# A two-layer graph network: edge features split in the message layer ahead, whole-block VectorE operations, 32-node ranges, and b2 written into the banks

## What was changed

- The 64 edge features of layer 1 are now loaded, split into high and low part and stored to a DRAM buffer (`eparts`) while layer 0 runs, by SP, ScalarE and GpSimd. Layer 1 loads both parts as one 128-row tile (high on rows 0 to 63, low on rows 64 to 127). Its two matmul passes become high weights on both parts and low weights on both parts.
- GpSimd in layer 1 only gathers.
- VectorE in layer 1 makes the gate sum, the first rest and the low part each as one operation of 1024 columns in place of two of 512, in a new order; the low part now includes the tile that GpSimd made.
- WIN, the range of nodes of a block's one-hot matmul, is 32 in place of 64.
- b2 is written into banks 4 and 5 by ScalarE (`seed`) ahead of each block, and the b2 matmul pass goes.

```diff
-WIN = 64
+WIN = 32
@@ SP, during layer 0
+            def load_attr(b, half, q):
+                if at_least(b, 2):
+                    sp.wait_ge(e_lo, b - 1)
+                w = tiles_of(b) * P // 2
+                for h in range(2):
+                    sp.dma_start(er[h * DE:(h + 1) * DE, q, 0:w], eaT[:, bass.ds(b * BLK + h * w, w)]).then_inc(e_loaded[q], 16)
+            def store_attr(b, half, q):
+                sp.wait_ge(e_lo, b + 1)
+                w = tiles_of(b) * P // 2
+                for h in range(2):
+                    sp.dma_start(eparts[:, :, bass.ds(b * BLK + h * w, w)].rearrange("n f e -> f n e"),
+                                 ex[h * DE:(h + 1) * DE, q, :, 0:w].bitcast(F32)).then_inc(e_stored[q], 16)
@@ SP, layer 1: load1
-                sp.dma_start(raw[0:DE, q, 0, 0:tiles_of(b) * P], eaT[:, bass.ds(b * BLK, tiles_of(b) * P)]).then_inc(loaded[1][q], 16)
-                sp.dma_start(raw[DE:P, q, 0, 0:tiles_of(b) * P], eaT[:, bass.ds(b * BLK, tiles_of(b) * P)]).then_inc(loaded[1][q], 16)
+                sp.dma_start(xh[:, q, 0, 0:e].bitcast(F32), eparts.rearrange("n f e -> (n f) e")[:, bass.ds(b * BLK, e)]).then_inc(loaded[1][q], 16)
@@ GpSimd
+            def attr_lo(b, q):                       # layer 0, between gather and lo
+                pool.wait_ge(e_hi, b + 1)
+                w = tiles_of(b) * P // 2
+                nc.gpsimd.tensor_tensor(ex[:, q, 1, 0:w], er[:, q, 0:w], ex[:, q, 0, 0:w].bitcast(F32),
+                                        ALU.subtract).then_inc(e_lo, 1)
...
-                if inside(b - 2):
-                    part2_last(b - 2, q)
-                if not isinstance(b, int) or b + 1 < NBLK:
-                    lo(1, b + 1, 1 - q, 1)
@@ ScalarE
+            def seed(b, c):
+                if at_least(b, 1):
+                    act.wait_ge(L[1]["m_done"], 2 * (b - 1) + c + 1)
+                elif c == 0:
+                    act.wait_ge(opened, 1)
+                    act.wait_ge(s_b2, 32)
+                nc.scalar.activation(bank[4 + c][:, :].rearrange("p (t d) -> p t d", t=2), b2b[:, :, :], ACT.Copy).then_inc(L[1]["seeded"], 1)
...
-                if not isinstance(b, int) or b + 1 < NBLK:
-                    hi(1, b + 1, half + (q == 1), 1 - q, 1)
                 if inside(b - 1):
                     gates(b - 1, 1 - q)
+                    if inside(b):
+                        for c in range(pairs_of(b)):
+                            seed(b, c)
@@ PE: scatter, c_tile
-                pe.wait_ge(S["mp2_done"], 2 * b + pairs_of(b))
-                if k == 1:
-                    pe.wait_ge(S["mp2_pool"], b + 1)
+                pe.wait_ge(S["mp2_done"], 2 * b + pairs_of(b) if k == 0 else b + 1)
...
-                if t % 2 == 0 and at_least(b, 1):
-                    pe.wait_ge(L[1]["m_done"], 2 * (b - 1) + c + 1)
-                passes = [(ones_r[:, :], b2r[:, :])]
-                passes += [(v[:, q, k, t * P:(t + 1) * P], w2[w][:, k, :]) for k in range(KD) for v, w in ((hh, 0), (hh, 1), (hl, 0))]
+                if t % 2 == 0:
+                    pe.wait_ge(L[1]["seeded"], 2 * b + c + 1)
+                passes = [(v[:, q, k, t * P:(t + 1) * P], w2[w][:, k, :]) for k in range(KD) for v, w in ((hh, 0), (hh, 1), (hl, 0))]
@@ VectorE, layer 1: the order of a step
                     if inside(b):
                         rl(b, q, 0)
-                    if inside(b - 2) and pairs_of(b - 2) == 2:
-                        part2(1, b - 2, q, 1)
-                    if inside(b):
                         rl(b, q, 1)
-                        gate_sum(b, half, q, 0)
-                        if pairs_of(b) == 2:
-                            gate_sum(b, half, q, 1)
+                        gate_sum(b, half, q)
                     if inside(b - 1):
                         m1(b - 1, 1 - q, 0)
-                        if pairs_of(b - 1) == 2:
-                            m1(b - 1, 1 - q, 1)
-                        if not gen:
-                            one_hot(1, b - 1, 1 - q, gen)
-                        rest(1, b - 1, 1 - q, 0)
+                    if inside(b - 2):
+                        low1(b - 2, q)
+                    if inside(b - 1) and not gen:
+                        one_hot(1, b - 1, 1 - q, gen)
                     if inside(b - 3) and not gen:
                         add_window(1, b - 3, 1 - q, gen)
                     if inside(b - 1):
                         if pairs_of(b - 1) == 2:
-                            rest(1, b - 1, 1 - q, 1)
-                        part2(1, b - 1, 1 - q, 0)
+                            m1(b - 1, 1 - q, 1)
+                        rest1(b - 1, 1 - q)
```

More of the change, by code:

```diff
@@ L110, in gnn_two_layers @@
         ptab = nc.dram_tensor("ptab", [NODES, 2 * D], F32, kind="Internal").ap()
+        eparts = nc.dram_tensor("eparts", [2, DE, TILES * P], F32, kind="Internal").ap()
         we1_raw = sb("we1_raw", [P, KD, HID])
@@ L124, in gnn_two_layers @@
         wn2 = sb("wn2", [P, KH, D])
-        b2pad_raw = sb("b2pad_raw", [P, D])
-        b2hi = sb("b2hi", [P, D], F32R)
-        b2r = sb("b2r", [P, D], F32R)
+        b2b = sb("b2b", [P, 2, D])
         ones_r = sb("ones_r", [P, P], F32R)
@@ L171, in gnn_two_layers @@
         xl = sb("xl", [P, 2, KD, BLK], F32R)
+        er = sb("er", [P, 2, BLK // 2])
+        ex = sb("ex", [P, 2, 2, BLK // 2], F32R)
         hh = sb("hh", [P, 2, KH, BLK], F32R)
@@ L188, in gnn_two_layers @@
         onehot = sb("onehot", [P, 2, TPB, WIN], BF16)
-        bank = [ctx.enter_context(nc.psum_tensor(f"bank{i}", [P, 512], F32)) for i in range(8)]
+        low_banks = [ctx.enter_context(nc.psum_tensor(f"bank{i}", [P, 512], F32)) for i in range(2)]
+        u_banks = ctx.enter_context(nc.psum_tensor("u_banks", [P, 1024], F32))
+        high_banks = [ctx.enter_context(nc.psum_tensor(f"bank{i}", [P, 512], F32)) for i in range(4, 8)]
+        bank = low_banks + [u_banks[:, 0:512], u_banks[:, 512:1024]] + high_banks
         s_we1, s_we2, s_w2, s_wp = two("s_we1_"), sem("s_we2"), sem("s_w2"), sem("s_wp")
@@ L202, in gnn_two_layers @@
                "oh_done", "acc_done", "u_mm", "rh_done", "rl_done",
-               "gate_in", "gate_done", "mp2_pool", "summed", "all_summed")} for k in range(2)]
+               "gate_in", "gate_done", "seeded", "summed", "all_summed")} for k in range(2)]
+        e_loaded, e_stored, e_hi, e_lo = two("e_loaded"), two("e_stored"), sem("e_hi"), sem("e_lo")
         loaded = [two("loaded_l0_"), two("loaded_l1_")]
@@ L209, in gnn_two_layers @@
         lnstep, xbn2_done, x1b_done, shift_done = sem("lnstep"), sem("xbn2_done"), sem("x1b_done"), sem("shift_done")
-        b2z = sem("b2z")
+        opened = sem("opened")
         xt_mm, xt_done, p_mm, p_done, fin_mm = (sem(n) for n in (
@@ L234, in load0, with step0 @@
                 sp.dma_start(raw[:, q, :, 0:tiles_of(b) * P], efT[:, :, bass.ds(b * BLK, tiles_of(b) * P)]).then_inc(loaded[0][q], 16)
+            def load_attr(b, half, q):
[10 more added lines that the diff above has]
+                                 ex[h * DE:(h + 1) * DE, q, :, 0:w].bitcast(F32)).then_inc(e_stored[q], 16)
+            def step0(b, half, q):
+                if inside(b):
+                    load0(b, half, q)
+                if inside(b - 2):
+                    load_attr(b - 2, half - 1, q)
+                if inside(b - 4):
+                    store_attr(b - 4, half - 2, q)
             def load1(b, half, q):
                 if at_least(b, 2):
-                    sp.wait_ge(L[1]["lo_done"], b - 1)
-                else:
-                    sp.wait_ge(L[0]["lo_done"], NBLK)
-                sp.dma_start(raw[0:DE, q, 0, 0:tiles_of(b) * P], eaT[:, bass.ds(b * BLK, tiles_of(b) * P)]).then_inc(loaded[1][q], 16)
-                sp.dma_start(raw[DE:P, q, 0, 0:tiles_of(b) * P], eaT[:, bass.ds(b * BLK, tiles_of(b) * P)]).then_inc(loaded[1][q], 16)
+                    sp.wait_ge(L[1]["u_mm"], 2 * (b - 1))
+                    sp.wait_ge(L[1]["h_mm"], KD * (b - 1))
+                else:
+                    sp.wait_ge(L[0]["h_mm"], NBLK * KH)
+                e = tiles_of(b) * P
+                sp.dma_start(xh[:, q, 0, 0:e].bitcast(F32), eparts.rearrange("n f e -> (n f) e")[:, bass.ds(b * BLK, e)]).then_inc(loaded[1][q], 16)
             load0(0, 0, 0)
@@ L256, in _ @@
             load0(3, 1, 1)
+            load_attr(0, 0, 0)
+            load_attr(1, 0, 1)
             sp.dma_start(w2_raw[:, :, :], rows(W2, D)).then_inc(s_w2, 16)
@@ L260, in _ @@
                     sp.dma_start(wp_raw[h * DE:(h + 1) * DE, g * D:(g + 1) * D], w[D:D + DE, :]).then_inc(s_wp, 16)
-            sp.wait_ge(pool_const, 2)
-            for row in (0, 32):
-                sp.dma_start(b2pad_raw[row:row + 1, :], b2).then_inc(s_b2, 16)
+            for n in range(2):
+                sp.dma_start(b2b[:, n, :], b2.partition_broadcast(P)).then_inc(s_b2, 16)
             for g, w in enumerate((W1, Wg)):
@@ L273, in _ @@
```

(119 more changed lines are left out.)

43 lines of the change are left out of this document (12 added, 31 removed).

## What the kernel has to compute

```python
# layer 0
e   = relu(edge_attr_256 @ We1 + be1) @ We2 + be2          # 256 -> 512 -> 256
msg = relu(x[src] + e)
h   = segment_sum(msg, dst)                                # 625 x 256
x1  = layernorm(x + relu(((1+eps)*x + h) @ Wn1 + bn1) @ Wn2 + bn2)
# layer 1 (the message layer of the gates)
ei   = concat([x1[src], edge_attr_64])                     # 320 wide
core = relu(ei @ W1 + b1) @ W2 + b2
gate = sigmoid(ei @ Wg + bg)
agg  = segment_sum(gate * core, dst)
out  = layernorm(x1 + layernorm(agg + x1) * gamma + beta)
```

## The kernel as it stood

| | before |
|---|---|
| median of three runs | 882.84 us |
| the profiled execution | 883.08 us, span 881.3 us |
| busy share of the span: PE, DVE, ACT, POOL | 95%, 72%, 48%, 59% |
| 560 to 850 us, busy: PE, DVE, ACT, POOL | 279.48, 253.98, 107.28, 236.28 us |
| chain that ended last | PE 63%, POOL 19%, issue 11%, DMA 3% |

### Its profile

How to read it: one execution, slowest core, us unless ns; L and a number is a source line. 1 busy time by engine, 2 the same in 40 slices (tenths; PEclk the granted TensorE clock), 3 DMA queues, 4 the chain that set the end, 5 groups by cost and what they waited for, 6 DMA issues and landing times.

```text
span 881.3 us, 19951 instructions
## 1 busy us (share of the span) xinstructions
PE 835.2 (95%) x7118; PEld 760.3 (86%) x7118; DVE 637.5 (72%) x1082; ACT 421.9 (48%) x651; POOL 523.2 (59%) x459
## 2 busy tenths in 40 slices
PE   6999999999999999999999989799999999999981
PEld 5799988899988999888999976699999999899981
DVE  4486667666677666767667655189989989899884
ACT  4465566655656556565566432143333334343321
POOL 3675556555565555565555301588888888788830
PEclk9899999999999999999999999799999999999996
DMA  4842333222332223322232201566666666666610
GB/s 153 269 139 73 96 95 95 83 64 91 95 95 83 71 83 95 95 90 83 65 95 60 61 4 46 142 197 190 186 181 180 182 187 192 179 193 183 178 35 31
DMA packets 45707, 103.94 MB, mean 118 GB/s; under 512 B 7981, under 2 KB 13593, under 8 KB 45674
## 3 DMA queue, kind: packets, MB, share of 16 engines
q0 software_dynamic: 20864, 63.89, 24.9%
q1 hardware_dynamic: 24378, 39.62, 14.8%
q10 hardware_dynamic: 432, 0.00, 0.0%
HBM read 100.93 MB, written 2.56 MB: 117 GB/s over the span
## 4 chain that ended last, share of the span: by engine, by line
PE 63%; POOL 19%; issue 11%; DMA 3%; DVE 2%; SPq 0%; ACT 0%; ACTq 0%; POOLq 0%; DVEq 0%
PE bank L539 26%; PE bank L555 26%; POOL xg L304 15%; PE bank L523 4%; POOL low L346 2%; POOL xl L313 2%; PE bank L708 1%; DMA be2b<-in_be 1%; DMA xg<-ptab,src_all 1%; PE bank L574 1%; PE bank L640 1%; PE bank L611 1%; DMA ptab<-mf_gate 1%; PE bank L673 1%; PE bank L679 1%
## 5 line engine op out<-in xcount | busy, mean ns | idle before, releaser
L313 POOL TENSOR_TENSOR xl<-raw,xh 128x1024 fp32r<-128x1024 f32 (+2 forms) x81 | 147.5, 1821 | 174.4 <-ACT xh L384 174.4
L304 POOL DMA_INDIRECT xg<-xtab,src_all x162 | 178.4, 1101 | 63.7 <-issue 39.9
L304 POOL DMA_INDIRECT xg<-ptab,src_all x162 | 165.1, 1019 | 54.5 <-issue 44.1
L555 PE MATMUL bank<-we_h,hh 128*128 128x256 f32 x648 | 181.2, 280 | 0.0
L555 PE MATMUL bank<-we_l,hh 128*128 128x256 f32 x648 | 181.0, 279 | 0.0
L555 PE MATMUL bank<-we_h,hl 128*128 128x256 f32 x648 | 180.9, 279 | 0.0
L845 DVE TENSOR_TENSOR hl<-hf,hh 128x512 fp32r<-128x512 f32 (+1 forms) x164 | 114.1, 698 | 76.1 <-ACT hf L409 75.4
L870 DVE TENSOR_TENSOR low<-rf 128x512 bf16<-128x512 f32 (+1 forms) x162 | 150.8, 932 | 0.1
L539 PE MATMUL bank<-xh,we_h 128*128 128x512 f32 (+1 forms) x328 | 134.4, 410 | 8.5 <-issue 6.4
L479 ACT ACTIVATE hh<-bank 128x512 fp32r<-128x512 f32 (+1 forms) x82 | 48.6, 593 | 194.4 <-PE bank L679 194.4
L406 ACT ACTIVATE hh<-bank,be1c 128x512 fp32r<-128x512 f32 (+1 forms) x164 | 112.1, 684 | 50.4 <-PE bank L539 36.3
(11 more groups left out here) (120 smaller groups left out, 1769.8 us busy)
## 6 DMA issues: line engine op xcount, KB each, us to landing
raw<-in_efT SPq DMA_DIRECT2D x40, 512.0 KB, 3.9
raw<-in_eaT SPq DMA_DIRECT2D x80, 128.0 KB
xg<-xtab,src_all POOLq DMA_INDIRECT x162, 3.2
xg<-ptab,src_all POOLq DMA_INDIRECT x162
ptab<-mf_gate SPq DMA_DIRECT2D x5, 250.0 KB
wn<-in_Wn SPq DMA_DIRECT2D x2, 512.0 KB
xn<-in_x SPq DMA_DIRECT2D x1, 625.0 KB
xtab<-yn SPq DMA_DIRECT2D x1, 625.0 KB
```

The lines of the kernel that those rows point to most:

```text
L304: nc.gpsimd.indirect_dma_start(xg[:, q, t, 0:width], None, table, bass.IndirectOffsetOnAxis(ap=src_all[:, b * TPB + t:b * TPB + t + 1].bit ...
L313: nc.gpsimd.tensor_tensor(xl[:, q, 0:n, 0:e], raw[:, q, 0:n, 0:e], xh[:, q, 0:n, 0:e].bitcast(F32), ALU.subtract).then_inc(L[k]["lo_done"], 1)
L555: mm = nc.tensor.matmul(bank[4 + c][:, (t % 2) * D:(t % 2 + 1) * D], v[:, q, k, t * P:(t + 1) * P], we2[w][:, k, :], start=(n == 0), stop= ...
```

## Timing with the edit

The edit hardly moved the run time (+0.36%).

The changed kernel takes 886.88 us (median of 20 runs, 883.25 to 888.77), the kernel before 882.99 us in the same series (20 runs). The ratio is 1.0036 with a 95% interval of 1.0024 to 1.0048: slower by about a third of a per cent.

A forecast was written before the change was run, and what follows sets the result against it. PE was taken to bound the edge-MLP stage, GpSimd the message layer, then a loop through VectorE's new order. 41 blocks winning 0.1 to 0.15 us, some 5 us, plus about 1 us of preparation gave 877 us, range 856 to 886.

The forecast's parts named there:

- the new loop: Message layer after the change: scatter waits for the whole-block low part; 7.3 us a block at most, about 7.1 to 7.2.
- The risk that was named for a slower end: Message layer: ScalarE's two seeds, waiting for the products, delay the next evacuation; 7.5 us a block, about 890 us.
- The block before: Message layer before the change: GpSimd's 290.8 us for 159 gathers, taken as 7.3 us per block of four.
- The forecast of 0.1 to 0.15 us won in each block: Message layer: 41 blocks each win this much from 7.3 us, some 5 us in all.
- The bound before: Message layer before the change: GpSimd binds; without subtraction and low part it needs 5.2 us per block and stops binding.
- wrote the b2 pass off: Message layer: dropping the b2 pass does not shorten the loop, since VectorE releases the scatter.
- The layer ahead: Edge-MLP stage, bound by PE: 24 scatter matmuls stay about 0.03 us apart with 32 columns, so the stage keeps its length.
- the preparation between the layers: Between the two stages: preparing the first block's split wins about 1 us.

The follow-up runs named there:

- four variants of it: Four edits of the changed kernel's VectorE order in the message layer, all else kept: 881.6, 869.56, 877.29 and 875.63 us.

## Looking back

### Why the prediction was wrong

**The main cause of the measured outcome.** The changed kernel puts the whole-block low part (the last of the three bf16 parts that PE's scatter sums) between VectorE's two products with the gate, and the scatter has to wait for it: 20.1 us of PE's time in the 230 us of steady message layer, once in every one of 32 blocks. With that one operation moved to the end of VectorE's step the same kernel takes 869.56 us in place of 886.88 us, and 1.4% less than the kernel before. So the placing of one VectorE operation turns a gain of 13 us into a loss of 4 us. A smaller second cause are gathers of GpSimd that are held while a whole-block operation of VectorE runs: with the rest (the second of the three parts) in halves and the low part left where the change puts it, the kernel took 881.6 us. The two are not wholly apart. The moved operation also shortened the gathers, from 1201 to 1004 ns, and in the kernel with the rest in halves the same move won only 4.3 us (877.29 us), with gathers that had grown to 1127 ns.

**The path of the new loop was forecast rightly, its size with some luck.** The prediction summed a loop of transposes, evacuation, gate sum, product, low part and scatter to 7.1 to 7.2 us a block. The trace shows this path. Its steps add up to 6.98 us in the shorter turns; about every second turn takes 7.25 us or more, for which the prediction had no term, and the average is 7.22 us. The risk that was named for a slower end, that ScalarE's writing of b2 into the banks would push back its next evacuation, did not come: that evacuation waits for PE (26.6 us in the 230), and the scatter waits for the low part.

**The block before was mis-sized: this is the step that failed.** The prediction took GpSimd for the bound of the message layer and divided its busy and idle time between 560 and 850 us, 290.8 us, by 39.75 blocks: 7.3 us. Busy and idle time together only give back the window's length, and this window holds the filling and the emptying of the pipeline. Between 600 and 830 us GpSimd made 130 gathers, 7.08 us for four; in the other 60 us of the window it made 29, 8.3 us for four. The window sums, one for each block, stood 7.10 us apart. The forecast of 0.1 to 0.15 us won in each block was the difference of two numbers 2% apart, and 0.2 us of error in the first took the gain away: 7.10 us became 7.22 us. Over the 36 blocks between the filling and the last four that lost 4.7 us; the filling lost 1.1 us and the last four blocks 3.3 us, which makes the layer's loss of 9.1 us.

**The bound before was named rightly, but the next one stood close behind it.** That GpSimd set the pace of the message layer is borne out: between 600 and 830 us it waited 0.3 us for another engine, while PE waited 4.9 us for gathered rows. But PE worked 225.08 of these 230 us, so its work alone would have taken an estimated 7.10 x 225.08 / 230 = 6.95 us a block, and the operations taken from GpSimd could win little by themselves. What the change took from PE (the b2 pass, half of the one-hot columns) brings PE's work down to an estimated 7.22 x 206.96 / 230 = 6.5 us a block, and with the low part moved the blocks did close up to 6.79 us. The prediction wrote the b2 pass off because VectorE would release the scatter. That was right for this order and hid that the order was the fault.

**The layer ahead gained more than nothing.** The prediction expected the scatter's 24 matmuls to keep their distance of about 0.03 us when the columns are halved. They went from 29 to 25 ns, and blocks of the first layer from 12.11 to 12.04 us: 3 us in 41 blocks. The Trainium skill, "TensorE: Matmul & The Clock Gate", section "Back-to-back issue gap", gives matmuls of 1 to 64 columns by themselves one issue floor of about 25 ns; the trace, with a weight load before each, agrees at 32 columns and not at 64, where it shows 29 ns. For the preparation between the layers the prediction allowed about 1 us. From the last window sum of the first layer to the first transposes of the second it was 48.5 us before, 46.4 us in the changed kernel and 48.0 to 48.4 us in four variants of it with the same code ahead, so that this microsecond is neither shown nor refuted.

### What to carry to other kernels

Price a steady stage by the distance of an event that comes once in each block, and leave out the filling of the pipeline; the busy and idle time of one engine over a wide window is not a period. The busiest engine is not always the bound either: here PE worked 98% of the stage, and GpSimd, at 84%, was the one that waited for nobody. When two engines stand within 2% of each other, price the block for both. When work is moved off an engine, ask for each consumer how late in its producer's order its last operand is made: an operation that the next stage needs belongs before the producer's own long waits, or a whole step ahead, as one moved line shows here with 17 us (some of it by shorter gathers). And two forecasts that differ by 2% carry no sign.

### What the runs showed of the hardware that was not expected

A gather on GpSimd that begins while VectorE runs an operation with both inputs in SBUF is held here. In the changed kernel a gather alone takes 0.95 us. The one that begins at 703.77 us, while the whole-block rest runs from 703.62 for 1.23 us, takes 1.89 us and ends at 705.66, which is 0.81 us after the rest ends. The 36 gathers of the message layer that begin in a rest and the 36 that begin in a low part all end 0.81 to 0.84 us after it does; those that begin while an operation with one input in PSUM runs (products, gate sums, evacuations) take 0.95 us as if alone. A gather that has begun before such an operation is not held, and the operation is not longer for it: the 36 low parts that begin inside a gather take 1.21 to 1.22 us. So the size of VectorE's operations counts only where a gather begins in one: with the changed kernel's whole operations gathers took 1201 ns on average in place of 1020, and 1018 with the rest in halves, but 1004 with both whole and the low part moved behind the rest. The Trainium skill, "SBUF — State Buffer", section "Who interferes with whom", says that a VectorE instruction with two SBUF inputs contends with a GpSimd instruction that reads SBUF and that the order of issue decides who blocks; the trace agrees where VectorE comes first, while with the gather first neither was longer. The same section infers that such additions and subtractions leave the making of DMA descriptors alone; these gathers show otherwise.

Halving the moving columns of a matmul from 64 to 32 shortened its distance to the next only from 29 to 25 ns, with the same 128 columns of weights to load before each.
